# A neighbourhood attention layer on one core: scores formed once, by query, with the maximum taken in the same instruction

### What does this kernel compute?

```python
def _L1_conv_ref(x, ...):
    # sh, sw: first row and column of each position's window, clipped at the border
    qkv = layer_norm(x, ln1_g, ln1_b) @ w_qkv + b_qkv        # 3 x 12 heads x 8
    q, kk, v = (qkv[0] * scale, qkv[1], qkv[2])
    k_nb, v_nb = gather(kk), gather(v)                       # 49 neighbours of each position
    scores = jnp.einsum('bnhwd,bnhwkd->bnhwk', q, k_nb) + bias[None]
    attn = jax.nn.softmax(scores, axis=-1)
    out = jnp.einsum('bnhwk,bnhwkd->bnhwd', attn, v_nb)
    x = x + (out @ w_proj + b_proj)
    y = layer_norm(x, ln2_g, ln2_b)
    return x + gelu(y @ w1 + b1) @ w2 + b2
```

### What does the change do?

The scores are formed once. The queries are cut into eight strips of two image rows (32 queries); four heads of a strip make the 128 columns of a dense stationary operand `qm`, and each strip meets the 128 keys of its own eight-row window. The result has queries (and heads) on the partitions. VectorE adds the bias and takes the maximum over the keys in one `tensor_tensor_reduce` per strip (24 per image), GpSimd subtracts the maximum (6 instructions of 128 x 512 per image), TensorE transposes (24 per image), and ScalarE's exponential reads the transposed bank. Gone are `maxima`, the bf16 bias matmuls, the masked keys `km`, the row of negated maxima with its DMA, and the copy of `xT` into `xi`. The sums of the exponentials come from ones put beside the values in `vaug`, and one matmul per half spreads them. The masked queries are still written by SyncE's DMAs, twelve per image (one per head and group), in runs of 32 queries (128 bytes) where before there were twelve per image for `km` and `qm` in longer runs; each DMA now has 24 rows x 8 strips of such pieces. The turns go from 11 to 10 and are written out without a loop, and the exponentials of units 4 and 5 of an image and its second half fall into the next turn. The windows of values go from 5 to 6. Its core:

```diff
+STRIPS = H // 2
+SQ = 2 * W
+FIRST = [min(win(2 * h), H - P // W) for h in range(STRIPS)]
+WINDOWS = sorted(set(FIRST))
+HALF = STRIPS // 2
+RUNS = [[(WINDOWS.index(r0), min(hs) - f * HALF, max(hs) + 1 - f * HALF) for r0 in WINDOWS
+         if (hs := [h for h in range(f * HALF, (f + 1) * HALF) if FIRST[h] == r0])] for f in range(2)]
 UNITS = 2 * GROUPS
-MAXIMA = 2 * UNITS
-BESIDE = [range(0, 2), range(2, 5), range(5, 8), range(8, 11), range(11, MAXIMA), range(0)]
-QB_ROWS = 11
-QB_KEYS = QB_ROWS * W
-QB_BASE = (0, H - QB_ROWS)
+LEAST = -3e38
...
+        def images(body):
+            for k in range(B + 2):
+                body(k if k < B else None, k - 1 if 0 < k <= B else None, k - 2 if k > 1 else None, k % 2)
...
-            sp.dma_start(biask[:, :, :], bias_score).then_inc(s_bk, 16)
-            def body(bp, ba, bb, bo, p):
-                if ba is not None:
-                    sp.wait_ge(nmT_done, ba + 1)
-                    sp.dma_start(qm[1 - p][QROWS:QROWS + 1, :, :, :].rearrange("p g i (k q) -> p (g i k) q", k=2).bitcast(F32),
-                                 nmT[:, :].bitcast(F32)).then_inc(nm_sent, 16)
+            sp.dma_start(bias_sb[:, :, :, :], bias).then_inc(s_bias, 16)
+            def body(bp, bs, bo, p):
                 if bp is not None:
-                    def masked(dst, src, groups, done):
+                    def masked(groups, done):
                         for i in range(HG):
-                            r = i * COPIES * HD
-                            sp.dma_start(dst[r:r + COPIES * HD, groups, i, :].bitcast(F32),
-                                         src[r:r + COPIES * HD, groups, :].bitcast(F32)).then_inc(done, 16)
+                            k = i * COPIES * HD
+                            for g in groups:
+                                sp.dma_start(qm[p][k:k + COPIES * HD, g, :, i, :].bitcast(F32),
+                                             qc[p][k:k + COPIES * HD, g, :, :].bitcast(F32)).then_inc(done, 16)
                     sp.wait_ge(split_done, 3 * bp + 2)
                     if is_turn(bp, 0) or is_turn(bp, 1):
-                        sp.wait_ge(s_init, (2, 5)[bp])
-                    masked(km[p], kc[p], slice(0, GROUPS - 1), km_ready)
+                        sp.wait_ge(s_init, 3 * bp + 2)
+                    masked(range(0, GROUPS - 1), qm_first)
                     sp.wait_ge(split_done, 3 * bp + 3)
-                    masked(km[p], kc[p], slice(GROUPS - 1, GROUPS), km_last)
-                    masked(qm[p], qc[p], slice(0, GROUPS), qm_ready)
-            images(sp, body)
+                    masked(range(GROUPS - 1, GROUPS), qm_last)
+            images(body)
...
+            def body(bp, bs, bo, p):
+                def less(u):
+                    pool.wait_ge(max_done, UNITS * bs + u + 1)
+                    nc.gpsimd.tensor_tensor(shown[u % 3][:, :, :], shown[u % 3][:, :, :],
+                                            nm[u % 3][:, :].unsqueeze(2).to_broadcast([P, HALF, P]), ALU.subtract).then_inc(less_done, 1)
+                if bs is None:
+                    return
+                for u in range(UNITS):
+                    less(u)
...
-                    if bb is not None:
-                        act.wait_ge(sb_done, UNITS * bb + u + 1)
-                        act.activation(prob[u % 3][:, :, :], prob[u % 3][:, :, :], ACT.Exp).then_inc(p_done, 1)
+            def body(bp, bs, bo, p):
+                def exp(b, u):
+                    if b is not None:
+                        act.wait_ge(t_ready, UNITS * b + u + 1)
+                        wait(act, pv_done, UNITS * b + u - 2)
+                        act.activation(prob[u % 3][:, :, :, :].rearrange("p h i q -> p (h i q)"), p_t[u % 2][:, :],
+                                       ACT.Exp).then_inc(p_done, 1)
+                def weigh(f):
+                    if bo is not None:
+                        act.wait_ge(pv_done, UNITS * bo + GROUPS * (f + 1))
+                        wait(act, on_done, 2 * bo + f - 1)
+                        act.activation(weighted[:, f * P:(f + 1) * P], p_o[f][:, PO], ACT.Copy).then_inc(weighted_done, 1)
...
                 def project_v():
                     if bp is None:
                         return
-                    pe.wait_ge(split_done, 3 * bp + 2)
-                    for j, (r0, _, _) in enumerate(BLOCKS):
-                        mm = pe.matmul(p_qk[1][:, j * C:(j + 1) * C], xi[p][:, r0 * W:r0 * W + P], wval_sb[:, :],
+                    pe.wait_ge(split_done, 3 * bp + 3)
+                    for j, r0 in enumerate(WINDOWS):
+                        mm = pe.matmul(p_v[:, j // 3, j % 3, 0:C], xT[:, bp * IMG + r0 * W:bp * IMG + r0 * W + P], wval_sb[0:C + 1, :],
                                        start=True, stop=True)
                     mm.then_inc(v_ready, 1)
...
                 def scores(u):
-                    if bb is None:
+                    if bs is None:
                         return
                     f, g = u // GROUPS, u % GROUPS
                     if u == 0:
-                        pe.wait_ge(nm_sent, 16 * (bb + 1))
-                    wait(pe, sb_done, UNITS * bb + u - 1)
-                    ps = p_s[u % 2][:, :].rearrange("p (i q) -> p i q", i=HG)
-                    for _, r0, h0, h1 in HALF_BLOCKS[f]:
-                        mm = pe.matmul(ps[:, :, (h0 - f * HALF) * W:(h1 - f * HALF) * W], kc[p][:, g, r0 * W:r0 * W + P],
-                                       qm[p][:, g, :, h0 * W:h1 * W], start=True, stop=True)
+                        pe.wait_ge(qm_first, 128 * (bs + 1))
+                    elif u == GROUPS - 1:
+                        pe.wait_ge(qm_last, 64 * (bs + 1))
+                    wait(pe, max_done, UNITS * bs + u - 1)
+                    for h in range(HALF):
+                        sh = f * HALF + h
+                        mm = pe.matmul(p_s[u % 2][:, h * P:(h + 1) * P],
+                                       qm[1 - p][0:QROWS, g, sh, :, :].rearrange("p i q -> p (i q)"),
+                                       kc[1 - p][0:QROWS, g, FIRST[sh] * W:FIRST[sh] * W + P], start=True, stop=True)
                     mm.then_inc(s_ready, 1)
-                def attend(u):
-                    if bb is None:
+                def turned(b, u):
+                    if b is None:
+                        return
+                    pe.wait_ge(less_done, UNITS * b + u + 1)
+                    wait(pe, p_done, UNITS * b + u - 1)
+                    for h in range(HALF):
+                        mm = pe.transpose(p_t[u % 2][:, h * P:(h + 1) * P], shown[u % 3][:, h, :], ident)
+                    mm.then_inc(t_ready, 1)
+                def attend(b, u, k):
+                    if b is None:
                         return
                     f, g = u // GROUPS, u % GROUPS
-                    pe.wait_ge(p_done, UNITS * bb + u + 1)
+                    pe.wait_ge(p_done, UNITS * b + u + 1)
                     if u == 0:
-                        pe.wait_ge(v_done, bb + 1)
+                        pe.wait_ge(v_done, b + 1)
+                        if is_turn(b, 0):
+                            pe.wait_ge(s_lte, CHUNKS)
                     if g == 0:
-                        wait(pe, x2_done, 2 * bb + f - 1)
-                    for n, (j, _, h0, h1) in enumerate(HALF_BLOCKS[f]):
-                        q = slice((h0 - f * HALF) * W, (h1 - f * HALF) * W)
+                        wait(pe, x2_done, 2 * b + f - 1)
+                    for n, (j, h0, h1) in enumerate(RUNS[f]):
                         for i in range(HG):
-                            pe.matmul(p_o[f][32 * i:32 * i + 32, q], vaug[p][:, j, HG * g + i, :],
-                                      prob[u % 3][:, i, q], start=(g == 0 and n == 0), stop=False)
-                    for i in range(HG):
-                        mm = pe.matmul(p_o[f][32 * i:32 * i + 32, PS], cst[:, K_ONES + 32 * g:K_ONES + 32 * g + 32],
-                                       prob[u % 3][:, i, :], start=False, stop=(g == GROUPS - 1))
+                            mm = pe.matmul(p_o[f][32 * i:32 * i + 32, h0 * SQ:h1 * SQ], vaug[k][:, j, HG * g + i, :],
+                                           prob[u % 3][:, h0:h1, i, :], start=(g == 0 and n == 0), stop=(g == GROUPS - 1),
+                                           skip_group_check=True)
                     mm.then_inc(pv_done, 1)
-                def output(b, f):
-                    if b is None:
+                def sums(f):
+                    if bo is None:
                         return
-                    pe.wait_ge(on_done, 2 * b + f + 1)
+                    pe.wait_ge(weighted_done, 2 * bo + f + 1)
+                    pe.matmul(p_o[f][:, PS], cst[:, K_ONES:K_ONES + P], weighted[:, f * P:(f + 1) * P],
+                              start=True, stop=True).then_inc(sums_ready, 1)
+                def output(f):
+                    if bo is None:
+                        return
```

(175 more changed lines are left out.)

212 lines of the change are left out of this document (50 added, 162 removed).

### Where does the old version spend its time?

One profiled execution on the slowest core, in us unless ns is written; L12 is line 12 of the kernel. 1 busy time (PEld: TensorE's weight loads), 2 busy tenths in 40 slices (PEclk: granted clock), 3 DMA queues, 4 the chain that ended last, 5 costly groups with the idle time before them and its releaser, 6 DMA issues.

```text
span 285.5 us, 8395 instructions
## 1 busy us (share of the span) xinstructions
PE 242.3 (85%) x3576; PEld 167.5 (59%) x3576; DVE 176.7 (62%) x424; ACT 95.4 (33%) x176; POOL 42.6 (15%) x36
## 2 busy tenths in 40 slices
PE   0366999999999368799898998989899868889995
PEld 0362337877778146476575766657576544654675
DVE  2461899400000795757889798787978898766001
ACT  3316671000000325245252523425252323618640
POOL 0031799910000011300000000000000000040100
PEclk9999999999999858979999999999999999658999
DMA  7129900000000001212020111202011120000101
GB/s 200 38 31 292 306 16 2 2 2 3 5 2 2 0 0 32 54 33 54 15 54 24 42 45 32 60 11 55 21 37 47 29 58 2 4 3 1 30 28 55
DMA packets 13279, 12.33 MB, mean 43 GB/s; under 512 B 5904, under 2 KB 12704, under 8 KB 12992
## 3 DMA queue, kind: packets, MB, share of 16 engines
q1 hardware_dynamic: 11504, 9.34, 12.5%
q0 software_dynamic: 400, 1.77, 2.5%
q10 hardware_dynamic: 1344, 0.76, 1.0%
HBM read 7.35 MB, written 0.79 MB: 28 GB/s over the span
## 4 chain that ended last, share of the span: by engine, by line
PE 66%; DVE 18%; issue 4%; ACT 4%; DMA 4%; SPq 1%; ACTq 0%; DVEq 0%; POOL 0%; POOLq 0%
PE bank L657 8%; PE bank L587 8%; PE bank L595 8%; PE bank L574 6%; PE bank L703 6%; DVE nm L953 5%; PE bank L681 5%; PE bank L721 4%; PE bank L784 4%; PE bank L683 3%; DVE den L975 3%; DMA vaug<-in_ow 3%; PE bank L724 3%; PE bank L774 3%; PE bank L666 2%
## 5 line engine op out<-in xcount | busy, mean ns | idle before, releaser
L953 DVE TENSOR_REDUCE nm<-bank 128x2 f32<-128x352 f32 x96 | 46.3, 518 | 8.6 <-PE bank L683 7.7
L474 ACT ACTIVATE prob<-prob 128x512 f32<-128x512 f32 x48 | 29.8, 629 | 43.3 <-DVE prob L943 43.3
L683 PE MATMUL bank<-km,qc 128*128 128x352 f32 x96 | 40.0, 444 | 0.0
L943 DVE TENSOR_TENSOR prob<-bank,biask 128x512 f32<-128x512 f32 x48 | 32.2, 685 | 7.3 <-PE bank L703 6.9
L681 PE MATMUL bank<-biasq,identb 128*128 128x352 bf16 x96 | 30.9, 322 | 4.7 <-DVE nm L953 3.2
L657 PE MATMUL bank<-xi,wqk_sb 128*96 128x256 f32 x96 | 28.7, 430 | 5.5 <-DVE kc L965 4.0
L703 PE MATMUL bank<-qm,kc 128*128 128x320 f32 (+1 forms) x144 | 27.2, 309 | 2.4 <-DMA qm<-nmT 1.9
L889 DVE TENSOR_TENSOR uh<-uh,bank 128x512 f32<-128x512 f32 x6 | 4.1, 688 | 35.8 <-PE bank L595 35.8
L703 PEld LDWEIGHTS bank<-qm,kc 128*128 128x128 f32 x144 | 22.0, 200 | 5.7 <-DMA qm<-nmT 2.2
L721 PE MATMUL bank<-prob,vaug 128*32 128x32 f32 (+2 forms) x1152 | 23.7, 215 | 0.0
L721 PEld LDWEIGHTS bank<-prob,vaug 128*32 128x32 f32 x1152 | 16.7, 116 | 10.7 <-issue 10.3
(11 more groups left out here) (103 smaller groups left out, 349.7 us busy)
## 6 DMA issues: line engine op xcount, KB each, us to landing
qm<-qc SPq DMA_DIRECT2D x32, 72.0 KB
biask<-in_bias_score SPq DMA_DIRECT2D x1, 1536.0 KB, 16.5
km<-kc SPq DMA_DIRECT2D x32, 48.0 KB
biasq<-in_bias_max POOLq DMA_DIRECT2D x1, 1056.0 KB, 10.2
x<-in_x SPq DMA_DIRECT2D x4, 192.0 KB, 5.8
x_sb<-in_x SPq DMA_DIRECT2D x4, 192.0 KB, 9.7
km<-kc SPq DMA_DIRECT2D x32, 24.0 KB
out<-x SPq DMA_DIRECT2D x4, 192.0 KB, 2.1
```

What stands on the lines that cost most here:

```text
L474: act.activation(prob[u % 3][:, :, :], prob[u % 3][:, :, :], ACT.Exp).then_inc(p_done, 1)
L683: pe.matmul(ps, qc[1 - p][:, g, f * P:(f + 1) * P], km[1 - p][:, g, n:n + 2, k0:k0 + QB_KEYS], start=False, stop=True).then_inc(max_ready, 1)
L943: nc.vector.tensor_tensor(prob[u % 3][:, :, :], p_s[u % 2][:, :].rearrange("p (i q) -> p i q", i=HG), biask[:, HG * g:HG * g + HG, f * P:( ...
L953: nc.vector.tensor_reduce(nm[:, n:n + 2, f], p_max[m % 2][:, 0:2 * QB_KEYS].rearrange("p (n k) -> p n k", n=2), AX_X, ALU.max).then_inc(ma ...
```

### How long did it take before?

| | us |
|---|---|
| median of 3 runs | 290.44 |
| profiled execution: time | 287.28 |
| profiled execution: span | 285.5 |
| TensorE busy with matmuls | 242.3 (85% of the span) |
| VectorE busy | 176.7 (62%) |
| ScalarE busy | 95.4 (33%) |
| GpSimd busy | 42.6 (15%) |
| 173.02 to 190.09, one turn: TensorE busy | 16.02 |
| the same turn: VectorE, ScalarE, GpSimd busy | 14.61, 6.16, 0.40 |

### What was predicted before the run?

Copies were expected to bound the attention's turns: 12.5 us first turn, seven turns of 15.5, 12 and 5 us to drain make 138 us against 157 before; 290 less 19 gives 271 us, range 256 to 286.

### What happened to the run time?

The edit cost 3.8% of the run time.

The kernel takes 305.98 us (median of 10 runs, 296.13 to 312.31) where the kernel before takes 287.46 us (median of 10, 284.21 to 292.95). The ratio is 1.038 with a 95% interval of 1.0275 to 1.0485; it compares each kernel's least disturbed runs. The new kernel scatters more than the one before, and its scatter is part of the finding: over all its executions the time follows, roughly, the mean granted clock of TensorE, from 296.13 us at 0.849 to 325.06 us at 0.734 (the kernel before: 0.952 in its profiled execution). The profiled execution is at the long end: 312.73 us, span 310.9.

What follows compares the result with a forecast made beforehand.

Steps and rivals of the forecast that it cites:

- The copies set the turn, 15.5 us: Attention turns: the masked queries' copies, not TensorE or VectorE, set each turn at 15.5 us, 1.5 less than before.
- the forecast's three terms: In a turn: eight DMA issues 6.6 us, landing 2 us, VectorE from first scores to next second split about 7 us.
- the way to the other side: 192 short pieces per DMA lengthen issue and landing to 1.4 us each; turn 20 us, about 302 us; slower by over 2% 0.06.
- TensorE needs 13 us a turn, VectorE 12: Attention turns: TensorE falls from 16.0 to near 13 us, VectorE from 14.6 to near 12; neither sets the turn alone.
- The step that failed: Seven attention turns were taken at 15.5 us each, with TensorE near 13; a lower clock was named only beside the slower case.
- its worst case: Slower DMA issue and landing: wait 13 us, turn 20 us, about 302 us; idle TensorE at a lower clock would add.
- The first turn, 12.5 us: Start of the attention stage: the first turn with its copies takes 12.5 us, ahead of seven turns of 15.5.
- the drain: End of the attention stage: 12 and 5 us after the seven turns, with the rest of the kernel keeping its length.

Runs made afterwards that it cites:

- merged copies and the burst: The changed kernel with the copies of groups 0 and 1 in one DMA per head and, once, 16 bf16 products before the first image's scores: 267.58 us.

### Why was the prediction wrong?

The forecast was 271 us (256 to 286), faster; the change made the kernel slower, 305.98 against 287.46 us. **The main cause is the wait of about 2.4 us for the copies of the masked queries at the start of a turn: it costs its own length, and it throws TensorE's clock from 2.4 to 1.2 GHz, from which the kernel's products bring it back late.** The run that shows it halved only the number of DMAs issued ahead of the first scores, from eight to four, with the same bytes and pieces: 268.29 us in place of 305.98. Its slowest execution, 275.69 us, is 20 us below the changed kernel's fastest, 296.13. In the two profiled executions the stretch from the first image's first scores to the last image's took 142.7 us with eight DMAs and 104.1 with four, and what follows took 55 us in both.

- *The copies set the turn, 15.5 us.* Near, and only at full clock (the forecast's three terms, 6.6, 2 and 7, add to 15.6). SyncE issues a DMA in 0.78 us, eight make 6.2 us, landing takes 2.4 and VectorE takes 7.4 from the first scores to the second split; the turn measured from 200.95 to 216.94 us is 16.0. Twice the pieces per DMA still issued in 0.78 us, so the number of short pieces did not lengthen the issue; what was feared of them, as the way to the other side, did not happen.
- *TensorE needs 13 us a turn, VectorE 12.* Near: 13.5 us with no wait at all, and 10.4 for VectorE, whose fused instruction takes 0.21 us a strip back to back where up to 0.29 was allowed.
- *The step that failed: every turn was priced at full clock.* The forecast had TensorE idle for some 2.5 us in each turn (15.5 less 13), and named a lower clock only beside its worst case. In the profiled execution the first four of the seven turns and the last ran at 1.2 GHz for all or most of their time; a full such turn is 24.3 us, with TensorE busy in all of it (the first, which has no earlier image to finish, is 18.4). From the first scores at 113.15 us to those of the last image at 255.82 us it took 142.7 us, where seven turns of 16.0 us are 112: 31 us lost to the clock, in an execution of 312.73 us. TensorE was idle for only 5.0 us of that stretch, since a slow turn hides the copies. By this estimate the execution would have been 282 us without the loss, the median of 305.98 holds about 24 us of it and the fastest, 296.13, about 14. With the clock held, the change would have been worth some 2%, inside the range of the forecast.
- *The first turn, 12.5 us.* Too small, and hidden by luck. The first scores were forecast 12.5 us after the stage's start at 101 us, and came at 113.15; but in this execution the stage's first transposition ran at 97.53 us, where in the profile before it ran at 100.86, and the first turn took 15.6 us. In four further executions with eight DMAs it took 15.6 to 15.8 us too, at the low clock. The number of turns behind it, seven, was right.
- *A term of the sum that was too small: the drain.* From the last image's first scores to the end the forecast had 12 + 5 us and the 27.5 us of tail, 44.5; it took 55.1 us (255.82 to 310.9), and 55.4 where the clock was up beforehand (209.51 to 264.9, with merged copies and the burst). The statistics and normalisation of three quarters of the tokens now stand in VectorE's queue ahead of the residual that frees the bank for TensorE's next weighted values: eight normalisations, 4.1 us, ran just before it, and TensorE waited 5.97 us for it. That is a good half of the 10.6 us that were missing; the rest was not taken apart. In the kernel before, the same stretch was 41.7 us (243.81 to 285.5), with the last image's maxima already done a turn earlier.
- *The rival that seemed likeliest after the result, the kind of instruction, fell.* With transpositions as plain products the kernel took 290.59 us and the clock held; with each transposition made twice, in transpose mode, 290.88 us and the clock held too. Two further bf16 products per unit, whose results are never read, gave 292.56 us. All three do the same thing: TensorE works longer in a turn, 16.3, 16.0 and 14.7 us in place of 13.5 at full clock, and the waits shrink from 2.4 us to between 0.2 and 1.9.

Over the traces, among waits for copies that began at full clock: with the change's own products (eight DMAs or four, the scores over 96 rows or 128) it fell at all eight of 1.29 to 2.42 us and at none of the six of 0.16 to 1.13; with transpositions as products at none of six of 0.19 to 1.40 us; with the bf16 products at two of seven of 1.20 to 1.87 us; and with doubled transpositions at one of seven (0.18 to 1.41 us), that of 0.97. The kernel before lost the clock once after a wait of 1.92 us, and once, at 122 us, without any over 0.8. So nearly all the falls come with such a wait, but its length doesn't decide alone: what TensorE does around it matters as well.

Not all of the low clock comes from these waits. In the profiled executions of all six edited kernels the clock was at 0.50 when the stage's first products ran, at 100 us, after TensorE had been idle for 4.2 us, and it stayed there to between 117 and 141 us, with first waits of 0.94 us or none. With four DMAs, where no wait followed, the first 26 us of the turns ran at the low clock all the same; in the changed kernel's own profile the clock had come back once by 110 us, and the first wait, 2.52 us, took it down again.

What stays open is why the recovery takes so unlike times. With the change's own products it took 3 us at one wait and over 15 at another, and it came up at 125 us in one execution (with 128 rows), at 141 in another and at 195 in a third, with TensorE busy without a gap for at least the last 9, 26 and 82 us before. With added work, of any of the three kinds, each fall inside the turns lasted under 5 us. In the one profile with a burst of wide products at the entry the clock came up within 5 us of it, and the kernel's own products then held it for 94 us. So these products hold a high clock but raise a low one unreliably; whether that is their width, the share of weight loads or something else was not separated, and 128 rows in place of 96 (297.31 us, 290.76 to 300.94) gave no clear answer.

### What carries over to other kernels?

Where a change makes TensorE wait a microsecond or two in every turn, don't add the wait alone: price the turn at both clocks (here 16.0 and 24.3 us), and look in the trace for what the clock did at waits of that length. Count the DMAs issued ahead of the instruction that waits, not their bytes: four merged ones in place of eight were worth 38 us here. And look at what a reordering puts ahead of the item on which the next stage depends; the drain grew by 13 us unnoticed.

### What did the runs show of the hardware that was not expected?

- TensorE can be busy in 81.85 of 81.85 us (113.15 to 195 in the changed kernel's profile) and be granted 1.2 GHz in all of them.
- A wait of 1.29 us was enough to take the clock from 2.4 to 1.2 GHz; one of 1.87 us with wider products around it was not.
- Adding work to the busiest engine made the kernel faster: from 305.98 to 290.88 us by doing every transposition twice.
- A DMA issue on SyncE's queue costs 0.78 us whether it has 192 or 384 pieces of 128 bytes.
- `tensor_tensor_reduce` runs as two instructions on VectorE, 0.285 us for the 128 columns and 0.082 us to read the maximum; back to back, one strip takes 0.21 us.
